# Attention loop: output matmuls one iteration later, queries one pair further ahead, reciprocals turned from 128x4

## The edit

In iteration p TensorE now makes the outputs of pair p - 4 in place of p - 3, and the queries of pair p + 3 in place of p + 2; ScalarE copies the queries accordingly, and pair 2's queries are made ahead of the loop. The reciprocal is taken of the 4 sums of a row (128x4), where it was taken of 16 copies of each (128x64); two transposes of 128x128, which read each reciprocal 16 times, stand in place of one of 128x256. The finished batch's output layer norm moves one iteration later on VectorE (out_raw, stats, moments, variances, out) and GpSimd (rstd, z, z_again).

```diff
--- before.py
+++ after.py
@@ -314,7 +314,7 @@
         gat = gat.rearrange("p (r c n) -> p r c n", r=RING, c=2)
 
         (c_xn, c_xnT, c_qr, c_bm, c_sc, c_p, c_nullo, c_oT, c_mp, c_small, c_gat, c_v, c_rec) = carve(
-            work, [512, 1024, 512, 4 * KEYS, 2 * KEYS, 4 * KEYS, DIM, 512, KEYS, 24, 1024, 2 * QT * DH, 64])
+            work, [512, 1024, 512, 4 * KEYS, 2 * KEYS, 4 * KEYS, DIM, 512, KEYS, 24, 1024, 2 * QT * DH, 4])
         c_gat = c_gat.rearrange("p (r c n) -> p r c n", r=QT, c=2)
         c_xn = c_xn.rearrange("p (i n) -> p i n", i=QT)
         c_xnT = c_xnT.rearrange("p (o k n) -> p o k n", o=2, k=KD)
@@ -328,7 +328,7 @@
         c_oT = c_oT.rearrange("p (r n) -> p r n", r=2)
         c_min = c_small[:, 0:4].rearrange("p (o i) -> p o i", o=2)
         c_sum = c_small[:, 4:12].rearrange("p (r o i) -> p r o i", r=2, o=2)
-        c_rec = c_rec.rearrange("p (i o n) -> p i o n", i=QT, o=2)
+        c_rec = c_rec.rearrange("p (i o) -> p i o", i=QT)
 
         oh16 = sb("oh16", [P, 256], F16)
         inv = sb("inv", [P, 48], U32)
@@ -1623,11 +1623,11 @@
                     pe_rows(pe, b + 1)
                 if j == 5 and not last:
                     pe_kv(pe, b + 1, 1 - odd)
-                over = (j + 2) // NPAIR
+                over = (j + 3) // NPAIR
                 if not (last and over):
-                    pe_queries(pe, p + 2, (j + 2) % NPAIR, (odd + over) % 2, b + over)
-                if s >= 0:
-                    pe_out(pe, s, s % NPAIR, s // NPAIR)
+                    pe_queries(pe, p + 3, (j + 3) % NPAIR, (odd + over) % 2, b + over)
+                if s >= 1:
+                    pe_out(pe, s - 1, (s - 1) % NPAIR, (s - 1) // NPAIR)
 
         def batches(eng, batch):
 
@@ -1642,14 +1642,14 @@
             pe_queries(pe, 0, 0, 0, 0)
             pe_queries(pe, 1, 1, 0, 0)
             pe_scores(pe, 0, 0, 0)
+            pe_queries(pe, 2, 2, 0, 0)
             batches(pe, pe_batch)
             pairs = NPAIR * BATCH
-            pe_sum(pe, pairs - 3, NPAIR - 3, BATCH - 1)
-            pe_z_logits(pe, BATCH - 2, psX)
-            pe_out(pe, pairs - 3, NPAIR - 3, BATCH - 1)
-            pe_sum(pe, pairs - 2, NPAIR - 2, BATCH - 1)
-            pe_out(pe, pairs - 2, NPAIR - 2, BATCH - 1)
-            pe_sum(pe, pairs - 1, NPAIR - 1, BATCH - 1)
+            for j in range(NPAIR - LAG, NPAIR):
+                pe_sum(pe, pairs - NPAIR + j, j, BATCH - 1)
+                if j == NPAIR - LAG:
+                    pe_z_logits(pe, BATCH - 2, psX)
+                pe_out(pe, pairs - NPAIR + j - 1, j - 1, BATCH - 1)
             pe_out(pe, pairs - 1, NPAIR - 1, BATCH - 1)
 
 
@@ -1722,8 +1722,8 @@
                     act_exp(act, p + 1, j + 1, ORDER[0])
                 if j == 4 and not last:
                     act_rowsT(act, b + 1, 1 - odd)
-                if not (last and j + 2 >= NPAIR):
-                    act_queries(act, p + 2, j)
+                if not (last and j + 3 >= NPAIR):
+                    act_queries(act, p + 3, j + 3)
                 if more:
                     act_exp(act, p + 1, j + 1, ORDER[1])
                 act_load_d(act, p)
@@ -1742,6 +1742,7 @@
             act_mask(act, 0)
             act_queries(act, 0, 0)
             act_queries(act, 1, 1)
+            act_queries(act, 2, 2)
             for o in ORDER:
                 act_exp(act, 0, 0, o)
             batches(act, act_batch)
@@ -1814,16 +1815,16 @@
         def dve_sums(dve, p, j):
             dve.wait_ge(C.p_ready, 4 * p + 4)
             wait(dve, C.blocks_turned, 3 * p)
-            nc.vector.reciprocal(c_rec, c_sum[:, j % 2, :, :].rearrange("p o i -> p i o").unsqueeze(3).to_broadcast([P, QT, 2, 16])
-                                 ).then_inc(C.rec_done, 1)
+            nc.vector.reciprocal(c_rec, c_sum[:, j % 2, :, :].rearrange("p o i -> p i o")).then_inc(C.rec_done, 1)
 
         def dve_recs(dve, p):
 
 
             dve.wait_ge(C.rec_done, p + 1)
-            nc.vector.transpose(out=c_x1[:, p % 2, :, 2 * (QT + 1):, :].rearrange("p b i q -> p i b q"),
-                                in_=c_rec.rearrange("p i o n -> p i (o n)").unsqueeze(2).to_broadcast([P, QT, 4, 32])
-                                ).then_inc(C.blocks_turned, 1)
+            for i in range(QT):
+                last = nc.vector.transpose(out=c_x1[:, p % 2, :, 2 * (QT + 1) + i, :].rearrange("p b (o n) -> p b o n", o=2),
+                                           in_=c_rec[:, i, :].unsqueeze(1).unsqueeze(3).to_broadcast([P, 4, 2, 16]))
+            last.then_inc(C.blocks_turned, 1)
 
         def dve_blocks(dve, p, j, o):
 
@@ -2071,7 +2072,7 @@
                 dve_recs(dve, p)
                 if s >= 0:
                     dve_o(dve, s, s % NPAIR)
-                if j == 3 and not first:
+                if j == 4 and not first:
                     dve_out_raw(dve, b - 1)
                 if j == 6 and not last:
                     dve_k(dve, b + 1)
@@ -2082,20 +2083,20 @@
                 if j == 3 and not last:
                     dve.wait_ge(C.row_step, 4 * b + 6)
                     dve_row_moments(dve, b + 1)
-                if j == 4 and not first:
+                if j == 5 and not first:
                     dve.wait_ge(C.out_step, 4 * b - 2)
                     dve_out_moments(dve, b - 1)
                 if more:
                     dve_scores(dve, p + 1, j + 1, ORDER[1])
-                if j == 3 and not first:
+                if j == 4 and not first:
                     dve.wait_ge(C.out_raw, 2 * b)
                     dve_out_stats(dve, b - 1)
                 if j == 3 and not last:
                     dve_row_variances(dve, b + 1)
                     dve_rows(dve, b + 1)
-                if j == 4 and not first:
+                if j == 5 and not first:
                     dve_out_variances(dve, b - 1)
-                if j == 5 and not first:
+                if j == 6 and not first:
                     dve_out(dve, b - 1)
                 dve_dispatch(dve, b, j, last)
 
@@ -2233,7 +2234,7 @@
                         pool_pairs_wait(pool, b + 1, h)
                     if j == 4 and n == 0:
                         pool.wait_ge(C.xn_ready, 2 * b + 2)
-                    if j == 6 and n == 1 and not first:
+                    if j == 7 and n == 0 and not first:
                         pool.wait_ge(C.z_step, 2 * b)
                     if not (last and over):
                         pool_bm(pool, b + over, p + 2, (j + 2) % NPAIR, o)
@@ -2243,11 +2244,11 @@
                         pool_add_bias(pool, b)
                     if j in (4, 5) and b >= 3:
                         pool_dispatch(pool, b - 3, 2 * (j - 4) + n)
-                    if j == 5 and n == 0 and not first:
+                    if j == 6 and n == 0 and not first:
                         pool_out_rstd(pool, b - 1)
-                    if j == 6 and n == 1 and not first:
+                    if j == 7 and n == 0 and not first:
                         pool_z(pool, b - 1)
-                    if j == 7 and n == 0 and not first:
+                    if j == 7 and n == 1 and not first:
                         pool_z_again(pool, b - 1)
                     if j == 7 and last:
                         pool_dispatch(pool, b - 2, 2 * n)
```

## The computation

```python
# L0: x = x + moe_b(moe_a(x))          8 experts, top 2, in both
# L1: x = x + moe_d(attention(x, bias, mask))   16 experts, top 2
def attention(x, attn_bias, mask):
    xn = layernorm(x, g_in)
    q = xn @ Wq                      # 16 heads of 64
    k, v = split(xn @ Wkv)           # one head, shared; a null key and value are put in front
    sim = q @ k.T * 64 ** -0.5 + attn_bias   # null_attn_bias for the null key
    sim = where(causal or masked, neg, sim)
    out = softmax(sim) @ v           # (8, 256, 16 * 64)
    return layernorm(out @ Wo, g_out)
```

## The kernel as it stood

| | before |
|---|---|
| median of 3 runs | 871.91 us (868.31 to 874.27) |
| profiled execution, its own time | 869.59 us |
| its span in the profile | 867.7 us |
| granted TensorE clock, mean | 0.941 |
| TensorE matmul busy | 734.9 us (85%) |
| VectorE busy | 509.3 us (59%) |
| GpSimd busy | 423.6 us (49%) |
| ScalarE busy | 346.2 us (40%) |
| DMA | 173.40 MB, mean 200 GB/s |

### One profiled run, no edit

How to read it: one execution, slowest core, us unless ns; L and a number is a source line. 1 busy time by engine, 2 the same in 40 slices (tenths; PEclk the granted TensorE clock), 3 DMA queues, 4 the chain that set the end, 5 groups by cost and what they waited for, 6 DMA issues and landing times.

```text
span 867.7 us, 15606 instructions
## 1 busy us (share of the span) xinstructions
PE 734.9 (85%) x4481; PEld 555.3 (64%) x4482; DVE 509.3 (59%) x1711; ACT 346.2 (40%) x1028; POOL 423.6 (49%) x506
## 2 busy tenths in 40 slices
PE   8859996867999999858888888787878868898878
PEld 5349963657999989735555555555545543887755
DVE  2704463672232232357888999899988956245437
ACT  3536611242222222145454444454544413765502
POOL 1266226505554852355565658575754624155430
PEclk9889997957999999979999999999989998999989
DMA  9635434427988673498866757676766762454346
GB/s 314 260 89 159 124 110 127 115 68 227 337 298 285 224 211 114 131 359 301 293 219 197 245 196 263 190 249 199 258 194 200 246 218 102 120 154 141 111 147 199
DMA packets 101035, 173.40 MB, mean 200 GB/s; under 512 B 10977, under 2 KB 77793, under 8 KB 99937
## 3 DMA queue, kind: packets, MB, share of 16 engines
q1 hardware_dynamic: 79392, 117.03, 41.1%
q0 software_dynamic: 10944, 30.03, 11.6%
q10 hardware_dynamic: 10624, 25.46, 8.6%
HBM read 111.86 MB, written 60.62 MB: 199 GB/s over the span
## 4 chain that ended last, share of the span: by engine, by line
PE 51%; DVE 19%; issue 15%; ACT 4%; DMA 4%; POOL 3%; another core or an unknown queue 2%; ACTq 1%; DVEq 0%; SPq 0%; POOLq 0%
PE psM L1511 5%; PE psH L856 4%; DVE work L1810 4%; PE psY L918 4%; PE psH L909 4%; PE psM L918 4%; PE psHT L909 4%; DVE region_bd L1835 3%; PE psH L660 3%; DVE work L1817 2%; PE psHT L856 2%; PE psHT L660 2%; PE psH L1487 2%; PE psY L864 2%
## 5 line engine op out<-in xcount | busy, mean ns | idle before, releaser
L1681 ACT ACTIVATE work<-work 128x129 f32<-128x129 f32 (+1 forms) x256 | 114.6, 449 | 143.2 <-DVE work L1810 143.0
L2157 POOL TENSOR_TENSOR work<-work,region_ac 128x386 f32<-128x386 f32 x128 | 119.9, 941 | 84.7 <-DVE work L1810 51.7
L1511 PE MATMUL psM<-region_ac,work 128*128 128x256 f32 x256 | 74.8, 416 | 39.6 <-DVE work L1844 33.2
L1511 PEld LDWEIGHTS psM<-region_ac,work 128*128 128x128 f32 x256 | 45.8, 196 | 65.3 <-DVE work L1844 61.1
L1835 DVE STREAM_TRANSPOSE region_bd<-work 128x384 f32<-128x384 f32 x128 | 73.2, 571 | 6.5 <-DMA c_blocks<-region_bd 5.9
L1363 POOL DMA_INDIRECT d_pairs<-work,home x47 | 46.1, 982 | 56.4 <-DVE home_f L1115 37.6
L1473 PE MATMUL psY<-work,region_ac 128*128 128x256 f32 x256 | 72.2, 406 | 0.5 <-ACT work L1675 0.5
L1352 POOL DMA_INDIRECT b_pairs<-work,home x39 | 38.0, 975 | 54.9 <-DVE work L1059 52.0
L856 PE MATMUL psH<-work,region_bd 128*128 128x128 f32 x472 | 61.4, 285 | 4.0 <-issue 1.7
L1344 POOL DMA_INDIRECT work<-in_x,inv x39 | 37.0, 950 | 54.3 <-DVE inv L1272 33.4
L856 PEld LDWEIGHTS psH<-work,region_bd 128*128 128x128 f32 x472 | 58.2, 201 | 5.5 <-ACT work L964 2.0
(11 more groups left out here) (365 smaller groups left out, 1614.9 us busy)
## 6 DMA issues: line engine op xcount, KB each, us to landing
c_blocks<-region_bd SPq DMA_DIRECT2D x64, 512.0 KB
region_bd<-c_blocks SPq DMA_DIRECT2D x64, 512.0 KB
region_bd<-in_b_w ACTq DMA_DIRECT2D x37, 512.0 KB
work<-d_rows SPq DMA_DIRECT2D x47, 132.0 KB
a_slots<-work SPq DMA_DIRECT2D x19, 256.0 KB
region_bd<-in_b_w SPq DMA_DIRECT2D x1, 4096.0 KB, 15.6
region_bd<-in_d_w SPq DMA_DIRECT2D x1, 4096.0 KB, 19.3
work<-d_pairs SPq DMA_DIRECT2D x16, 256.0 KB
```

The source lines that it names most:

```text
L1511: last = pe.matmul(psM[:, i * DIM:(i + 1) * DIM], c_oT[:, j % 2, i * P:(i + 1) * P], c_wo[:, j, :], start=(j == 0 and i == 0), stop=(j == ...
L1681: nc.scalar.activation(c_p[:, j % 2, o, a:z], c_sc[:, o, a:z], ACT.Exp, scale=-1.0, bias=c_min[:, o, i:i + 1], accum_out=c_sum[:, j % 2, o ...
L2157: pool.tensor_tensor(c_bm[:, 2 * (j % 2) + o, :], c_mp, c_bias[:, 2 * j + o, :], ALU.subtract).then_inc(C.bm_ready, 1)
```

## Timing with the edit

Change in run time: -2.9%.

| | before | after |
|---|---|---|
| median of 10 runs | 872.88 us (866.77 to 876.54) | 847.16 us (840.25 to 853.85) |
| span in the profile | 867.7 us | 847.4 us |
| TensorE matmul busy | 734.9 us | 727.7 us |
| VectorE busy | 509.3 us | 493.4 us |
| granted TensorE clock, mean | 0.941 | 0.933 |

The ratio after to before is 0.9712, with a 95% interval of 0.9671 to 0.9753; by the medians it is 25.7 us less.

What follows compares the result with a forecast made beforehand. The prediction took attention's loop to be bound by a ring through VectorE and TensorE, not by one engine. From 872 us it took 24 for the ring and 7 for the reciprocal, added 1: about 842 us, 826 to 860.

Steps and rivals of the forecast that it cites:

- The ring: In attention's loop over 64 head pairs, product, output matmuls, scores and VectorE's wait close a cycle; cutting it gives 24 us.
- light iteration: Iteration of attention's loop over pairs of heads, 4.45 us from product to product before; its floor was put near 3.75 us.
- the floor: In attention's loop, TensorE busy 33.69 us of 40, 84%, was to stop a 4.45 us iteration's gain near 3.75 us.
- The discount: Of 10 us guessed from reciprocal and transpose over 64 pairs, only 7 count, where VectorE bounds the iteration.
- The small terms: One more query at the start and the later last output were to cost 1 to 2 us.
- The way to the other side: Small transposes cost 0.5 us more a pair, loop hits GpSimd's masks or block transfers: 904 us; slower by over 1% 0.05.

## Review

### Why the total came out as predicted while two of its terms did not

The forecast was 842 us, 826 to 860, from 872; the change measured 847.2 us, ratio 0.971 (0.967 to 0.975).

**The main cause.** Two parts of the change made the gain, about half each. Turning the reciprocals from 128x4, put alone into the kernel before, took it from 872.1 to 856.4 us, 15.7 us less. The rest of the change, with the old reciprocal put back, took it to 859.7 us, 12.4 us less. Together they give 25.7 us, close to the sum of 28.1; on top of the other, the reciprocals bring 12.6 us and the rest 9.2. Of that rest only the outputs' place, with the layer norm steps that move with it, counts: queries a pair further ahead alone measured 871.0 us, and the changed kernel without them 845.3 us.

**The ring: right in kind, twice too large.** The prediction said that VectorE's product releases the output matmuls, that the next scores stand behind these, and that VectorE waits for the scores, 0.94 us in a light iteration. That held: a light iteration went from 4.45 us to 3.59 us, where 3.75 was forecast, and the outputs hardly ever wait for a product any more. With the old reciprocal put back, light iterations took mostly 3.4 to 3.7 us, so the ring's cut alone gave them about what was forecast. The step that failed is the sum, 31.7 us of idle time x 0.7 / 0.94 = 24 us; it measured 12.4 us, and of the idle time 17.1 us were left. Three things are in the difference; how much each of them made is not measured:

- Not all 31.7 us were the ring's. Up to 450 us into the run 13.1 us of them lie in the first two batches, and 11.1 us are still there after the change (10.1 with the old reciprocal put back); past 450 us, 18.6 us fell to 4.2 (7.0). Of the 11.1 us, 2.6 lie before the very first scores. Later in this stretch VectorE has no routing to do and TensorE is the floor, as the prediction had it: from 415 to 425 us it was busy for all 10.00 us, VectorE for 8.11. The next stage's weight loads, which run beside the start at a DMA share of 0.88, are not the cause of this idle time: with the weights loaded later 10.2 us of it remained. They cost time of their own, which moves with them: the start shortened from 63.4 to 53.1 us and a later batch grew from 38.3 to 51.7, at the same total.
- For most of the loop the floor was put on the wrong engine. The prediction took TensorE's busy share, 84%, as what stops the gain. In the batches with token routing VectorE is the fuller one: with the ring cut and the old reciprocal, it was busy for 39.17 of a batch's 40.69 us, and the batch had taken 41.97 us before at the same granted clock. The prediction read that VectorE was busy 36.30 us of 40 and used it only to discount the reciprocal.
- Work that was not changed got slower. The routing's comparison on VectorE (32 columns) went from 6.8 us in all to 13.2 with the old reciprocal put back, and to 14.1 with the whole change; with only the reciprocal changed it took 4.2. The trace shows it running beside an addition of GpSimd (see the section on the hardware); that this makes it slow was not tried.

One rival stays open. In the execution traced with the old reciprocal put back, two batches ran at granted clocks of 0.88 and 0.94 and took 4.0 and 2.3 us longer than one at 1.00 with nearly the same work on VectorE. If the clock made that, the ring's cut is worth more than this run showed.

**The reciprocal: too small by half.** The prediction guessed that reciprocal and transposes would go from 0.91 to 0.75 us a pair, 10 us in all, and counted 7 of these, for the iterations in which VectorE bounds. They went to 0.60 us. The reciprocal alone fell from 509 to 135 ns; two transposes of 128x128 take 0.50 us together where one of 128x256 took 0.445. The discount was wrong too: the reciprocal stood on the ring, between scores and product, so light iterations gained as well. With only the reciprocal changed a light iteration took 4.13 us in place of 4.45, with VectorE's wait for the scores still 0.94 us. Alone it was worth 15.7 us.

So the one error (24 against 12.4) was made good by the other (7 against 15.7), by luck. A total near the forecast is no proof of its terms.

**The small terms.** One or two us were forecast for one more query at the start and the later last output. The first block transpose came 2.34 us after the first scores where it had come after 1.70, and the last out_raw 1.92 us after the last product where it had come after 1.65: 0.9 us.

**The way to the other side.** It was that small transposes cost 0.5 us more a pair and that the freed loop runs into GpSimd or the block transfers. The first did not come: the pair took 0.31 us less. The second did in part. TensorE's wait for returned blocks rose from 7.4 to 54.0 us, but it had the time: VectorE's wait for the sums rose by 3.5 us only.

### What to carry to other kernels

A wait that closes a ring is worth only the distance to the next floor, so take that floor from the engine with the fullest stretch, batch by batch, and take the waits from the stretch where the ring really binds, not from the whole page. An instruction inside such a ring gains twice: on the ring while it binds, and on its engine once it is cut; of the 0.31 us x 64 = 19.8 us saved on VectorE's reciprocals and transposes here, 15.7 came off the total with the ring whole, and 12.6 with it cut. Compute a reciprocal before its values are copied out, not after: let the next operation's read make the copies.

### What the runs showed of the hardware

The reciprocal's time grows with its columns: 509 ns at 64 columns and 135 ns at 4, so 6.2 ns for each between the two, where the transpose takes 572 ns at 384 and 290 at 128, 1.1 ns each. (The five reciprocals of 16 columns in other stages took about 253 ns, more than a straight line between the two gives.) The Trainium skill, "VectorE: DVE Perf Modes", section "First, the fixed hardware budget", says that the reciprocal is an iterative divide that runs with a repeat count. The trace agrees in kind: a column of it costs between five and six times one of the transpose.

A small VectorE operation can take far longer beside a GpSimd operation. In the kernel before, the routing's first comparison of a batch starts together with an indirect DMA of GpSimd (timeline: start us, length us):

```profile
519.92 0.23 DVE L1905 TENSOR_TENSOR region_bd<-region_bd 128x32 f32<-128x32 f32 x1
519.93 0.99 POOL L2223 DMA_INDIRECT d_rows<-region_bd  x1 [0.17 <-issue]
```

After the change it starts 0.31 us into that DMA, and GpSimd's mask addition (L2158) comes right behind the DMA:

```profile
515.55 0.99 POOL L2224 DMA_INDIRECT d_rows<-region_bd  x1 [0.16 <-issue]
...
515.86 1.77 DVE L1906 TENSOR_TENSOR region_bd<-region_bd 128x32 f32<-128x32 f32 x1
...
516.56 1.02 POOL L2158 TENSOR_TENSOR work<-work,region_ac 128x386 f32<-128x386 f32 x1
...
517.67 0.19 DVE L1908 TENSOR_TENSOR region_bd<-region_bd,rank 128x32 f32<-128x32 f32 x1
```

The comparison took 1.77 us in place of 0.23 and ended 0.05 us behind the mask addition. It was so in four batches, and in a fifth 1.13 us in place of 0.20, which makes 7.1 of the 7.3 us. In each of the four batches another comparison stood beside the mask addition in both kernels and took about 0.8 us before and 0.87 after. Not every GpSimd operation does this: at 477.50 in the kernel before, a comparison took 0.20 us beside one of GpSimd's on 128x2 (L2190, 0.70 us).

The Trainium skill, "GPSIMD Engine Reference", section "Specifications", says that GpSimd shares its interfaces to SBUF with VectorE and contends with VectorE instructions that have two SBUF inputs. The trace agrees in that the slow comparison reads two tensors from SBUF and ends with GpSimd's addition. Why it waits although it starts, by the trace, 0.70 us ahead of that addition stays open. No run here moved the one away from the other, so that the 7.3 us would come back is read from the trace, not tried.
